# Fused attention and gated feed-forward on eight cores: weight tiles cast into the ring and stored from it, a reordered fill, and the last block's sums on TensorE

### What is the reference?

```python
def attn(x, Wqkv, bqkv, Wout, bout):          # per token: 32 channels of 64
    xc = x.reshape(N, Ls, 32, 64)
    q, k, v = split(einsum('nlck,cki->nlci', xc, Wqkv) + bqkv, 3)
    scores = einsum('nlcd,nled->nldce', q, k) / 8.0   # one outer product for each feature d
    attn = softmax(scores, axis=-1)
    ctx = einsum('nldcm,nlcd->nldm', attn, v).transpose(0, 1, 3, 2)
    return (einsum('nlck,ko->nlco', ctx, Wout) + bout).reshape(N, Ls, 2048)

def ffn(x, w_gate, w_up, w_down):             # 2048 -> 8192 -> 2048
    return (silu(x @ w_gate.T) * (x @ w_up.T)) @ w_down.T

x = x + layernorm(attn(layernorm(x)))
x = x + layernorm(ffn(layernorm(x)))          # x: 4 x 4096 x 2048, float32
```

### What does the change do?

1. 78 of the 192 weight tiles, spread evenly over the order of use, are cast into `wc` during the fill. The other 114 are cast from float32 straight into the ring in window 0. Of these, 45 are stored from the ring to `wc` in window 0; the other 69 are cast into the ring again in window 1 and stored to `wc` then. A buffer of the ring is filled again only after its store is done. No tile is cast to `wc` after the fill.
2. In the fill the orders differ: TensorE sums the exponentials before the q, k, v projections, and contracts before the sums of the layer norms; ScalarE copies q, k and v before the layer-norm work; VectorE computes the variance of kind A one step later and of both kinds ahead of the scores. The second x chunk is loaded ahead of the q and v weights, and the bias rows are made and moved in two halves.
3. For window 3's result, the residual is loaded early into the free `xn2` buffer. For 6 of 8 blocks VectorE only multiplies by the scale, TensorE adds residual, offset and product in PSUM, and ScalarE copies them to the staging area; 2 blocks stay on VectorE. Stores are 512 KB instead of 1024 KB. 24 matmuls run ahead on TensorE, their result unused.

```diff
+ON_PE = 6
+LAST_ORDER = (0, 1, 2, 6, 3, 4, 5, 7)
+WARM = 24
...
-PRECAST = 140
-LEAD = 88
+PRECAST = 78
...
-STAGES = {"sq1": 0, "ao": 1, "sq3": 1, "st1": 1, "st3": 2, "msqA": 2, "rstdA": 3, "norm3": 3, "norm1": 4,
-          "sq2": 4, "st2": 5, "msqB": 5, "rstdB": 6, "norm2": 6}
-BEFORE_FIRST = dict(STAGES, st3=1, msqA=1, rstdA=1, norm3=1, sq2=2, st2=2, msqB=2, rstdB=2, norm2=2)
-BEFORE_LATER = dict(STAGES, st3=1, msqA=2, rstdA=2, norm3=2, sq2=2, st2=3, msqB=3, rstdB=3, norm2=3)
+STAGES = {"sq1": 0, "ao": 1, "sq3": 1, "st1": 1, "st3": 2, "msqA": 2, "varA": 3, "rstdA": 3, "norm3": 3, "norm1": 4,
+          "sq2": 4, "st2": 5, "msqB": 5, "varB": 6, "rstdB": 6, "norm2": 6}
+BEFORE_FIRST = dict(STAGES, st3=1, msqA=1, varA=1, rstdA=1, norm3=1, sq2=2, st2=2, msqB=2, varB=2, rstdB=2, norm2=2)
+BEFORE_LATER = dict(STAGES, st3=1, msqA=2, varA=2, rstdA=2, norm3=2, sq2=2, st2=3, msqB=3, varB=3, rstdB=3, norm2=3)
...
+def precast(i):
+
+    return (i + 1) * PRECAST // GRP > i * PRECAST // GRP
+
+
+def cast_no(i):
+
+    return i * PRECAST // GRP
+
+
+def kept(w, i):
+
+    return not precast(i) and w == (0 if (i - cast_no(i)) % 5 in (1, 3) else 1)
+
+
 def direct(w, i):
 
-    return w == 0 and i >= PRECAST
-
-
-def paced(n):
-
-    if n < PRECAST:
-        return 12 * (n - LEAD) // 5
-    return GRP + 2 + 12 * (n - PRECAST) // 5
+    return kept(w, i) or w == 0 and kept(1, i)
+
+
+def stores_from(n):
+
+    return sum(kept(*divmod(t, GRP)) for t in range(n % RING, n + 1, RING))
...
-    for n in range(GRP):
-        order.append((min(n / 1.1 - 7, G0) if n <= LEAD else slot_of(max(1, paced(n))), "cast", n))
-    for i in range(PRECAST, GRP):
-        order.append((slot_of(i - RING) + 0.5, "direct", i))
+    for n in filter(precast, range(GRP)):
+        order.append((min(cast_no(n) / 1.1 - 7, G0), "cast", n))
+    for n in range(2 * GRP):
+        if direct(*divmod(n, GRP)):
+            order.append((slot_of(n - RING) + 0.5 if n >= RING else G0 - 5, "direct", n))
...
+            load_x(1)
             p.dma_start(out=wqkv_sb.ap()[:, 16 * 128:32 * 128], in_=wqkv_d[:, 16 * 128:32 * 128]
                         ).then_inc(sem["wq_in"], 16)
             p.dma_start(out=wqkv_sb.ap()[:, 32 * 128:48 * 128], in_=wqkv_d[:, 32 * 128:48 * 128]
                         ).then_inc(sem["wv_in"], 16)
-            load_x(1)
...
                 if kind == "direct":
                     b = n % RING
-                    p.wait_ge(sem["ffn_mm"], n - RING + 1)
+                    if n >= RING:
+                        p.wait_ge(sem["ffn_mm"], n - RING + 1)
+                        if stores_from(n - RING):
+                            p.wait_ge(sem[f"w_kept{b}"], 16 * stores_from(n - RING))
                     p.dma_start(out=w_sb[b].ap(), in_=w_source(n % GRP)).then_inc(sem[f"w_cast{b}"], 16)
                     continue
-                b = n % CAST_SEMS
-                if n > LEAD:
-                    p.wait_ge(sem["ffn_mm"], max(1, paced(n)))
-                if n >= CAST_SEMS:
-                    p.wait_ge(sem[f"cast{b}"], 16 * (n // CAST_SEMS))
+                at = cast_no(n)
+                b = at % CAST_SEMS
+                if at >= CAST_SEMS:
+                    p.wait_ge(sem[f"cast{b}"], 16 * (at // CAST_SEMS))
                 p.dma_start(out=wc[n * 128:(n + 1) * 128, :], in_=w_source(n)
...
+                    if stores_from(n - RING):
+                        s.wait_ge(sem[f"w_kept{b}"], 16 * stores_from(n - RING))
+                if precast(i) and w == 0:
+                    s.wait_ge(sem[f"cast{cast_no(i) % CAST_SEMS}"], 16 * (cast_no(i) // CAST_SEMS + 1))
+                elif w and kept(w - 1, i):
+                    t = n - GRP
+                    s.wait_ge(sem[f"w_kept{t % RING}"], 16 * stores_from(t))
                 s.dma_start(out=w_sb[b].ap(), in_=wc[i * 128:(i + 1) * 128, :]
                             ).then_inc(sem[f"w_in{b}"], 16)
+
+            def keep_w(n):
+                b = n % RING
+                i = n % GRP
+                s.wait_ge(sem[f"w_cast{b}"], 16 * casts_into(n))
+                s.dma_start(out=wc[i * 128:(i + 1) * 128, :], in_=w_sb[b].ap()
+                            ).then_inc(sem[f"w_kept{b}"], 16)
...
+            def last_residual():
+                for b in range(XR):
+                    s.wait_ge(sem[f"x2_out{b}"], 16 * len(range(b, NS, XR)))
+                s.wait_ge(sem["fin_done"], 8 * (NW - 1))
+                s.dma_start(out=x2l.rearrange("p (s c) -> p s c", s=SPW),
+                            in_=x2v[:, SPW * (NW - 1):, :]).then_inc(sem["x2l_in"], 16)
+
+            def last_store(b):
+                if b < ON_PE:
+                    s.wait_ge(sem["last_out"], 2 * b + 2)
+                else:
+                    s.wait_ge(sem["fin_done"], 8 * (NW - 1) + b - ON_PE + 1)
+                s.dma_start(out=yTv[:, 2 * b:2 * b + 2, (NW - 1) * W:],
+                            in_=last_stage(2 * b, 2).rearrange("p (f t) -> p f t", f=2)
+                            ).then_inc(sem[f"y_out{b // 2}"], 16)
...
-            s.wait_ge(sem["brow_done"], 1)
-            for part in range(3):
-                s.dma_start(out=brow_sb.ap()[8 * part:8 * part + 8, :],
-                            in_=gated[0:8, (4 + part) * 1024:(5 + part) * 1024]
-                            ).then_inc(sem["brow_in"], 16)
+            for h in range(2):
+                for part in range(3):
+                    s.wait_ge(sem["brow_done"], 3 * h + part + 1)
+                    s.dma_start(out=brow_sb.ap()[8 * part:8 * part + 8, 512 * h:512 * h + 512],
+                                in_=gated[0:8, (4 + part) * 1024 + 512 * h:(4 + part) * 1024 + 512 * h + 512]
+                                ).then_inc(sem["bk_in" if h == 0 else "brow_in"], 16)
...
+                if w == NW - 1 and m == 16:
+                    last_residual()
+                if g == TAIL + 2:
+                    for b in LAST_ORDER:
+                        last_store(b)
                 for _, ww, i in groups_of(g + 2):
                     n = GRP * ww + i
+                    if n >= 3 and kept(*divmod(n - 3, GRP)):
+                        keep_w(n - 3)
...
+            def last_sums():
+                t.wait_ge(sem["stat_free"], len(phase))
+                for i in range(WARM):
+                    t.matmul(out=sps.ap(), lhsT=ident_sb.ap(), rhs=wqkv_sb.ap()[:, 0:W],
+                             start=True, stop=True, skip_group_check=True)
+                t.wait_ge(sem["ao_done"], NS)
+                t.wait_ge(sem["qkv_out"], 8 * NS)
+                t.wait_ge(sem["x2l_in"], 16)
+                for f in range(2 * ON_PE):
+                    out = last_banks[f % 5]
+                    if f >= 5:
+                        t.wait_ge(sem["last_out"], f - 4)
+                    t.matmul(out=out.rearrange("p (s t) -> p s t", s=SPW), lhsT=ident_sb.ap(),
+                             rhs=x2lv[:, f, :, :], start=True, stop=False, skip_group_check=True)
+                    if f == 0:
+                        t.wait_ge(sem["b4_done"], NW)
+                    t.matmul(out=out, lhsT=ident_sb.ap(), rhs=b4_sb.ap(),
+                             start=False, stop=False, skip_group_check=True)
+                    t.wait_ge(sem["mul_done"], f // 2 + 1)
+                    t.matmul(out=out, lhsT=ident_sb.ap(),
+                             rhs=xn2_sb[(NW - 1) % 2].ap()[:, f * W:(f + 1) * W],
+                             start=False, stop=True, skip_group_check=True).then_inc(sem["last_mm"], 1)
...
+                    if 0 <= g - 1 < G1:
+                        sum_z(g - 1)
                     if 0 <= s + 1 < NS:
                         qkv(s + 1, k)
-                    if 0 <= g - 1 < G1:
-                        sum_z(g - 1)
+                    if 0 <= g - 2:
+                        context(g - 2)
                     stats_in(g, "st1", "A", 1)
-                    if g == EDGE + 1:
-                        context(g - 2)
                     stats_in(g, "st3", "A", 3)
                     stats_in(g, "st2", "B", 2)
-                    if 0 <= g - 2 and g != EDGE + 1:
...
+                if g <= EDGE and 0 <= s + 1:
+                    qkv_out(s + 1, k)
...
+                if EDGE < g < EDGE + 3:
+                    inv_z(g - 1)
...
+                if w == NW and m == 2:
+                    for f in range(2 * ON_PE):
+                        a.wait_ge(sem["last_mm"], f + 1)
+                        a.activation(out=last_stage(f), in_=last_banks[f % 5], func=AF.Copy
+                                     ).then_inc(sem["last_out"], 1)
...
+            def last_mul(b):
+                y3 = xn2_sb[(NW - 1) % 2].ap()[:, b * 2 * W:(b + 1) * 2 * W].rearrange(
+                    "p (f t) -> p f t", f=2)
+                return v.tensor_tensor(out=y3, in0=y3, in1=over_f(a4_sb.ap(), 2), op=ALU.mult)
+
+            def last_finish():
+                v.wait_ge(sem["rstd4_done"], NW)
```

(123 more changed lines are left out.)

5 lines of the change are left out of this document (1 added, 4 removed).

### Where does the old version spend its time?

The page is one execution under the profiler, slowest core; times in us unless marked ns, Lnnn a source line. Parts: engine busy times, 40 slices in busy tenths (PEclk is TensorE's granted clock), DMA queues, the critical chain, the costliest instruction groups (busy, mean ns, idle before and its releaser), DMA issues.

```text
span 3506.7 us, 57793 instructions; the slowest of 8 cores (3497.5 to 3506.7 us)
## 1 busy us (share of the span) xinstructions
PE 3263.7 (93%) x19475; PEld 1575.8 (45%) x19475; DVE 2545.0 (73%) x2894; ACT 2111.3 (60%) x3566; POOL 147.9 (4%) x286
## 2 busy tenths in 40 slices
PE   5777779999999999999999999999999999999996
PEld 4555534444444444444444444444444444444442
DVE  6888867999998899899998899899988542211002
ACT  6888856777766666677766676777766332222000
POOL 1111100000001100000000000000000000000000
PEclk9888899999999999999999999999999999999998
DMA  9999999999957789888844455444444466555554
GB/s 117 114 113 115 128 163 195 197 194 203 197 126 125 132 194 211 201 196 191 199 141 132 127 168 178 139 138 137 141 130 130 136 194 187 154 153 151 149 149 139
DMA packets 161474, 550.80 MB, mean 157 GB/s; under 512 B 17384, under 2 KB 17408, under 8 KB 161184
## 3 DMA queue, kind: packets, MB, share of 16 engines
q1 hardware_dynamic: 120672, 409.11, 39.5%
q0 software_dynamic: 40512, 138.00, 30.3%
HBM read 659.80 MB, written 125.83 MB: 224 GB/s over the span
## 4 chain that ended last, share of the span: by engine, by line
PE 62%; DVE 18%; issue 11%; ACT 5%; DMA 3%; DVEq 1%; ACTq 0%; POOL 0%; SPq 0%; POOLq 0%
PE fps L455 36%; PE fps L476 17%; DVE es_sb L871 5%; DVE es_sb L841 3%; DVE zs_sb L852 2%; PE cps L520 2%; PE sps L583 2%; DMA w_sb<-wc 2%; PE fps L536 2%; DVE zs_sb L849 2%; ACT es_sb L769 1%; DVE es_sb L875 1%; DVE m_sb L882 1%; PE qps L566 1%; ACT gated_sb L769 1%
## 5 line engine op out<-in xcount | busy, mean ns | idle before, releaser
L455 PE MATMUL fps<-xn_sb,w_sb 128*128 128x512 bf16 x8192 | 1817.7, 380 | 35.7 <-DMA w_sb<-wc 25.8
L455 PEld LDWEIGHTS fps<-xn_sb,w_sb 128*128 128x128 bf16 x8192 | 784.7, 98 | 1006.8 <-issue 99.0
L476 PE MATMUL fps<-gated_sb,w_sb 128*128 128x512 bf16 x4096 | 914.5, 380 | 0.0
L769 ACT ACTIVATE es_sb<-es_sb 128x4096 bf16<-128x4096 bf16 x239 | 868.0, 3632 | 24.9 <-DVE es_sb L841 24.6
L476 PEld LDWEIGHTS fps<-gated_sb,w_sb 128*128 128x128 bf16 x4096 | 390.1, 98 | 483.2 <-issue 32.5
L871 DVE TENSOR_TENSOR es_sb<-es_sb,u_sb 128x4096 bf16<-128x4096 bf16 x239 | 547.9, 2292 | 25.7 <-DVE u_sb L867 1.2
L841 DVE TENSOR_TENSOR es_sb<-q_sb,kd_sb 128x4096 bf16<-128x4096 bf16 x239 | 546.0, 2285 | 7.6 <-PE cps L520 7.6
L640 ACT ACTIVATE e_sb<-fps 128x512 f32<-128x512 f32 x256 | 152.2, 595 | 596.9 <-PE fps L455 596.8
L882 DVE TENSOR_TENSOR m_sb<-m_sb,fps 128x512 bf16<-128x512 bf16 x256 | 175.0, 683 | 342.0 <-ACT m_sb L654 341.6
L852 DVE TENSOR_TENSOR zs_sb<-zs_sb 128x1024 bf16<-128x1024 bf16 x570 | 267.9, 470 | 60.7 <-DVE zs_sb L849 0.9
L875 DVE TENSOR_TENSOR es_sb<-es_sb 128x2048 bf16<-128x2048 bf16 x189 | 231.5, 1225 | 20.3 <-DVE es_sb L871 0.9
(11 more groups left out here) (87 smaller groups left out, 1872.1 us busy)
## 6 DMA issues: line engine op xcount, KB each, us to landing
w_sb<-wc SPq DMA_DIRECT2D x716, 512.0 KB, 4.0
wc<-wgH POOLq DMA_DIRECT2D x64, 512.0 KB, 19.2
wc<-wuH POOLq DMA_DIRECT2D x64, 512.0 KB, 19.0
wc<-wdH POOLq DMA_DIRECT2D x64, 512.0 KB, 8.7
w_sb<-wdH POOLq DMA_DIRECT2D x52, 512.0 KB, 6.0
yT<-gated_sb SPq DMA_DIRECT2D x16, 1024.0 KB, 6.8
xs_sb<-xH POOLq DMA_DIRECT2D x32, 256.0 KB, 12.7
x2w<-xs_sb SPq DMA_DIRECT2D x32, 256.0 KB, 6.9
```

What stands on the lines that cost most here:

```text
L455: mm = t.matmul(out=fps[(i + 2) % 4].ap(), lhsT=w_sb[n % RING].ap()[:, ft * 128:(ft + 1) * 128], rhs=xn2_sb[w % 2].ap()[:, ft * W:(ft + 1) ...
L476: mm = t.matmul(out=fps[2 + dt % 2].ap(), lhsT=w_sb[n % RING].ap()[:, sh * 128:(sh + 1) * 128], rhs=gated[:, h * W:(h + 1) * W], start=(h ...
L769: a.activation(out=es, in_=es, func=AF.Exp, scale=0.125).then_inc(sem["exp_done"], 1)
```

### What were the times without the change?

| | us |
|---|---|
| median of 3 runs (3510.07 to 3511.64) | 3510.99 |
| the profiled execution | 3508.22 |
| its span on the slowest core, core 7 | 3506.7 |
| spans of the eight cores | 3497.5 to 3506.7 |

### Faster or slower?

Run time went down by 1.6%.

The changed kernel took 3456.38 us beside 3511.12 us for the kernel before on the same chip. The ratio is 0.9842, with a 95% interval from 0.9826 to 0.9859: 54.7 us, or 1.6%, faster. The profiled execution of the changed kernel has a span of 3454.9 us on its slowest core, core 2 (3451.2 to 3454.9 us over the eight). Times are medians of all executions, in some of which a part of the cores ran slower at a lower granted clock; over the others alone no median here is more than 1.1 us lower, and the ratios and intervals rest on those others.

The account below looks back on a forecast made before the run. The prediction took the fill as an in-order pipeline with VectorE and ScalarE nearly full, and TensorE as bounding windows 0 and 1. Its terms, 32 + 4 + 12 + 10 = 58 us, taken as 54, gave 3457 us, range 3432 to 3482.

Parts of the forecast that it names:

- How the tiles are spread: Windows 0 and 1: weight-tile load spread evenly, named beside one cast and one store per tile; half the wait counted, 12 us.
- The step on the windows: Windows 0 and 1: TensorE lost 25.8 us to weight tiles; one cast and one store per tile save half, 12 us.
- The step on the fill: Fill: moving the variance a step later saves 32 us; x chunk 1 passing two weight loads at the start saves 4 us.
- the order: Fill: variance a step later, exponentials summed first; about two thirds of VectorE's 48.7 us wait for the squared mean, 32 us.
- an earlier start: Start of the fill: x chunk 1, holding ScalarE up to 8.4 us, passes two weight loads; 4 us, other waits close behind.
- The step on the end: End: six blocks shared by three engines, VectorE needs about 10 us, overlapping stores set the end near 3496; 10 us less.
- The strongest case against the change: 183 ring casts, 114 buffer-holding stores: TensorE waits 0.6 us per cast, 110 us, about 3565 us; slower by over 0.2% at 0.05.

### Why the total came out and its parts did not

The prediction was 3457 us and the time 3456.4 us, but two large terms of its sum were wrong in size and in opposite directions. Of the forecast of 58 us, from which 4 were taken off, 36 us were for the fill (the attention alone, before the first weight tile), 12 us for windows 0 and 1 (the first two quarters of the feed-forward), and 10 us for the end. The two traces show 14.9, 29.5 and 7.9 us (and half a microsecond lost in windows 2 and 3). The place of each gain was right. That an excess of 21 us and a lack of 17.5 us nearly cancelled was luck, and so in part was the kernel before: on two other chips it took 3498.9 and 3499.7 us, and the gain there is 46 us.

**The main cause is the weight scheme.** With the weight tiles put back to the old scheme and all else changed, the kernel took 3492.1 us instead of 3453.6 us (on chips where the kernel before took 3498.9 and 3499.7 us). The difference lies in window 0 (805.7 us instead of 773.2) and window 1 (788.4 instead of 778.3): 42.6 of the 43 us by which the two traces differ, 38.5 us in the medians. TensorE waited 25.7 us in 11 waits for tiles in window 0 alone; in the changed kernel it waits for no tile there. No tile is now cast from HBM to HBM while a window runs. In the kernel before, casts left over from the fill went on until 486 us, 31 us into window 0, with the DMA engines full (share 1.01 from 480 to 530 us), and nine of the 512 KB loads of the ring (the five buffers that the weights pass through), each of which TensorE uses up in 3.6 us, came late. In the changed kernel the last cast is issued 35 us before window 0 opens. How the tiles are spread, to which the prediction gave a part, is not the cause: with the 78 casts given to the first 78 tiles instead of spread evenly, the kernel took 3453.7 us, on the chip of the 3492.1 us. The smaller number of casts in the fill (78 instead of 89) and the absence of casts later on were not separated. The trace of the kernel before hints at both: from 530 to 900 us in window 0 paced casts went on at a share of 0.95 to 0.98 and TensorE waited for no tile, but in window 1, where there is no backlog, it waited 10.8 us at a share of 0.99. The Trainium skill ("DMA: Bandwidth & Descriptors", section "Issuing engines are not separate DMA queues") says that transfers started by different engines end up on the same 16 DMA engines and interleave. The trace agrees: loads issued by SyncE were late while they and GpSimd's casts together held the share at 1.01.

**The step on the windows was undersized, 12 us for 29.5.** It took half of the 25.8 us of waits, and it priced a cast from HBM to HBM by a median of 8.7 us, which is that of 64 of the 192 casts; the other 128 took 19 us. All but 0.2 us of the waits went. A wait can also cost more than its length. After a wait of 2.74 us the next 16 matmuls took 5.30 us, with the granted clock at a mean of 0.68 from 487.4 to 492.7 us, and the 16 after them 3.61 us at 1.00; so the clock was for a part of that stretch at 1.2 GHz, the lower of its two levels, after TensorE had stood idle. Other waits, of up to 2.98 us, were followed by matmuls at full speed. The Trainium skill ("TensorE: Matmul & The Clock Gate", Part 1) calls the throttled state the default, which activity releases; the slow matmuls behind an idle stretch agree with it.

TensorE's busy time in window 0 fell from 763.85 to 758.36 us for the same matmuls. Only about half of these 5.5 us goes with the tiles: in the kernel before with the weight scheme alone changed, which waits for no tile, TensorE was busy for 761.13 us. (The columns are window 0 of that kernel, its length, busy us and instructions of PE, PEld, DVE, ACT and POOL, granted clock, DMA share, GB/s.)

```profile
458.50:1233.70 775.20, 761.13 (x4274) 345.88 (x4274) 690.66 (x805) 551.19 (x1028) 64.44 (x122) 1.00 0.75 166
```

The rest goes with the faster fill: the first 16 matmuls of window 0 took 5.17 us before and 4.17 us after, at a granted clock of 0.70 (454.6 to 460 us) and 0.89 (439.7 to 445 us). Windows 0 and 1 took 775.2 and 778.5 us with the weight scheme alone (on another chip), so 27 of the 29.5 us are the scheme's and some 2 us the fill's.

**The step on the fill was oversized, 36 us for 14.9.** It was 32 us for the order (4 us for each of eight chunks of eight steps) and 4 us for an earlier start. Two things were overlooked.
- The wait that was removed was not the only one close behind it. VectorE had waited 48.7 us in nine waits for ScalarE's squared mean; now it is 5.5 us in two. But VectorE now waits 27.9 us for ScalarE's inverse of the sum, where it was 6.9 us, and 12.5 us for the scale, where it was 1.7. From first scores to first scores, the seven chunks behind the first took 50.7 us each on average before (355.1 us in all); after the change six of the seven take 47.8 to 48.1 us: 3 us of the 4 forecast. VectorE's busy share rose from 83% to 90% (200 to 300 us), and ScalarE's from 82% to 85%. The order as a whole is worth 20.5 us: with the fill's order put back alone the kernel took 3474.1 us.
- A faster fill asks for its data earlier, and the queue did not deliver it earlier. The sixth x chunk stands behind some 30 casts in GpSimd's queue, which go at one per 5 us whatever the compute does; it was issued at 155 us before and at 158 us after. ScalarE now waited 10.4 us for it, and one chunk took 58.9 us; 13.0 of VectorE's 27.9 us are beside this wait. It took back 11 us, more than the start gained (the first scores came 2.5 us earlier where 4 were forecast). With the x chunks queued about four casts earlier, and nothing else changed, the wait was gone and the kernel took 3445.2 us, 8.4 us less.

**The step on the end came near, 7.9 us for 10.** VectorE's part shrank from 23.3 us to 9.9 us as forecast (from the offset's product to its last sum). The stores then set the end, but took longer than counted: eight of 512 KB landed in a median of 7.5 us each, against 4.2 us for each of four of 1024 KB before. Of the 4.19 MB most went out from 3441 to 3453 us at 294 GB/s with a DMA share of 1.07, while an old store, running by itself, moved 384 GB/s at a share of 1.02 (3487 to 3489 us). Why the rate is lower was not tested, and no run put the end or the start back alone.

**The gains do not add.** The prediction summed them and took 4 us off, but apart they are worth less than together. All changes but the weight scheme take the kernel from 3498.9 to 3492.1 us, 7 us. The weight scheme alone takes it from 3499.7 to 3486.7 us, 13 us. Together they take 46 us there, 26 more. A part of the reason is in the queue: the fill's casts go at one per 5 us, in the slower fill as in the faster one. When the compute of the fill gets faster and the casts stay, the backlog reaches further into window 0 (63 us instead of 31), and window 0 takes 805.7 us instead of 793.1. That is 13 of the 26 us. The other 13 us are about as much as the kernel before takes more on the chip of its trace (3511.1 us) than on these. It has no trace from these chips, so where this half lies stays open.

The strongest case against the change, 183 casts into the ring (the traced kernel has 182) that each make TensorE wait 0.6 us for a buffer held by a store, did not occur: no wait for a tile is left in window 0, and 0.2 us in window 1.

### What carries over to other kernels?

When an in-order pipeline that was paced by its compute engines gets faster, look at the queue that feeds it: a transfer standing behind bulk work can keep its old time and become the next wait, as the sixth x chunk did. Look at the matmuls after a wait of TensorE too, as they may run at a lower clock (5.30 us instead of 3.61 for 16). And test two changes both together and apart before adding them up: here 7 and 13 us made 46.

### What did the runs show of the hardware that was not expected?

- A float32-to-bfloat16 cast of a tile (512 KB of bfloat16) within HBM took a median of 19 to 20 us to land in the full fill, and about one was finished every 5 us, at some 115 GB/s with a DMA share of 1.01. The same cast straight into the ring landed in a median of 5.6 to 6.5 us in windows whose share was 0.75.
- The kernel before took 3511.1 us on one chip and 3498.9 and 3499.7 us on two others, 11 to 12 us apart, while the changed kernel, which hardly waits for weight tiles, took 3456.4 and 3453.6 us. That it is the waits that differ between chips is likely and was not shown.
